# Five chained convolutions: another filling order for ScalarE and VectorE, and idle products on TensorE

## The diff under test

ScalarE's and VectorE's lists for the first steps are in another order, with `take` (input) apart from `distance`, and `front` apart from `round_half`. TensorE does products of the raw weights with themselves into banks 2 and 3 of the set that the next chunk clears: 16 after each of two roundings ahead of (0, 0), and 8 each ahead of (1, 0) and (1, 1). The queue of SyncE issues a load ahead of two stores instead of behind them.

```diff
+AHEAD = {(1, 0): 2, (1, 1): 2}
@@ sync
             for s in range(LAST + 2):
+                load(2 * s + 8)
                 store(s - 4, 0)
                 store(s - 4, 1)
-                load(2 * s + 8)
+                load(2 * s + 9)
                 store(s - 4, 2)
                 store(s - 4, 3)
-                load(2 * s + 9)
@@ tensor
+            def keep_warm(l, i, n):
+                wait_for_banks(l, i, 0)
+                wait_for_banks(l, i, 1)
+                for _ in range(n):
+                    for p in range(2):
+                        lanes = slice(HALF * p, HALF * (p + 1))
+                        for z in range(2):
+                            pe.matmul(psum[HALF * z:HALF * (z + 1), TURN[l, i] % 2, 2 + p, 0:WCOLS],
+                                      raw[lanes, 0:HALF], raw[lanes, :], start=True, stop=True, skip_group_check=True)
...
             pe.wait_ge(cleared, 1)
+            pe.wait_ge(w0_landed, 16)
+            pe.wait_ge(q_ready, 2)
+            keep_warm(0, 0, 4)
+            pe.wait_ge(q_ready, 3)
+            keep_warm(0, 0, 4)
             for s in range(-1, LAST + 1):
                 for l, i in order_of(s):
+                    if (l, i) in AHEAD:
+                        keep_warm(l, i, AHEAD[l, i])
                     conv(l, i)
@@ scalar
+            def take(u):
+                if u > len(PARTS):
+                    return
+                act.wait_ge(x_landed[(u - 1) % XBUFS], 16 * ((u - 1) // XBUFS + 1))
+                sign_and_magnitude(u)
...
             sign_and_magnitude(0)
             act.wait_ge(middle_ready, 1)
-            take_x(0)
+            distance(0)
+            take(1)
+            distance(1)
+            take(2)
+            take(3)
+            distance(2)
+            take(4)
+            distance(3)
             act.wait_ge(consts_landed, 64)
             act.activation(flat[:], ml[:, 1:2], ACT.Relu).then_inc(flat_ready, 1)
-            take_x(1)
-            take_x(2)
-
-            take_half(6)
-            act.wait_ge(consts_landed, 64)
+            distance(4)
+            take(5)
+            take(6)
+            distance(5)
             evacuate_aligned(0)
-            take_half(7)
+            take(7)
+            distance(6)
+            distance(7)
+            take(8)
             evacuate_shifted(1, 0)
-            take_half(8)
             evacuate_aligned(1)
+            distance(8)
             act.activation(absc[:, 0:1], scl[:, 0:1], ACT.Abs).then_inc(ln_step, 1)
             act.activation(absc[:, 1:2], scl[:, 1:2], ACT.Abs, scale=scl[:, 2:3]).then_inc(ln_step, 1)
-            take_half(9)
+            take(9)
             evacuate_shifted(1, 1)
-            take_half(10)
+            distance(9)
             evacuate_aligned(2)
+            take(10)
+            distance(10)
+            take(11)
...
@@ vector
             front(0)
+            back(0, wq[:], None)
             front(1)
-            back(0, wq[:], None)
-            posit_of(0)
-            posit_of(1)
+            round_half(0)
+            front(2)
+            front(3)
+            round_half(1)
+            front(4)
+            round_half(2)
+            round_half(3)
+            front(5)
+            front(6)
...
+            round_half(4)
+            front(7)
+            round_half(5)
+            round_half(6)
+            front(8)
+            round_half(7)
+            front(9)
...
+            round_half(8)
+            front(10)
             residual(0)
-            posit_half(9)
+            round_half(9)
+            front(11)
+            evacuate_band1(0)
+            front(12)
...
-            evacuate_band1(0)
-            posit_half(10)
+            round_half(10)
+            round_half(11)
             residual(1)
-            posit_half(11)
+            front(13)
+            evacuate_band1(1)
+            round_half(12)
+            front(14)
+            residual(2)
+            round_half(13)
+            front(15)
             dve.wait_ge(b_out_step, 2)
-
-            for s in range(3, LAST):
+            result(0)
+
+            for s in range(4, LAST):
```

More of the change, by code:

```diff
@@ L450, in distance @@
                                ).then_inc(dist_ready, 1)
+            def take(u):
[3 more added lines that the diff above has]
+                sign_and_magnitude(u)
             def take_half(k):
-                if k < len(PARTS):
-                    act.wait_ge(x_landed[k % XBUFS], 16 * (k // XBUFS + 1))
-                    sign_and_magnitude(k + 1)
+                take(k + 1)
                 if k <= len(PARTS):
@@ L535, in _ @@
                            bias=cst[:, C_ONE:C_ONE + 1]).then_inc(ln_step, 1)
-            take_half(11)
             evacuate_shifted(1, 2)
-            take_half(12)
+            take(12)
             evacuate_shifted(3, 0)
+            distance(11)
             evacuate_aligned(3)
+            distance(12)
             hidden(0)
-            take_half(13)
+            take(13)
             evacuate_shifted(1, 3)
-            take_half(14)
+            distance(13)
             evacuate_shifted(3, 1)
+            take(14)
             evacuate_aligned(4)
-            take_half(15)
+            distance(14)
+            take(15)
             hidden(1)
+            take(16)
+            distance(15)
             for s in range(4, LAST):
@@ L596, in back, with round_half @@
                 last.then_inc(q_ready, 1)
[L598 to L602, removed]
+            def round_half(k):
                 v, h = PARTS[k]
@@ L611, in posit_half @@
                      q[:, slots, 0:2 * PITCH] if r1 % RING_Q == 1 else None)
-            def posit_of(v):
-                posit_half(2 * v)
-                posit_half(2 * v + 1)
+            def posit_half(k):
+                if k >= len(PARTS):
+                    return
+                front(k + 2)
+                round_half(k)
             def evacuate_band1(i):
@@ L654, in _ @@
             front(0)
+            back(0, wq[:], None)
             front(1)
-            back(0, wq[:], None)
-            posit_of(0)
-            posit_of(1)
-            dve.wait_ge(ramp_ready, 1)
+            round_half(0)
[7 more added lines that the diff above has]
+            front(6)
             dve.wait_ge(consts_landed, 64)
-            for band in range(BANDS):
-                dve.tensor_scalar(logs[:, band, :], ramp[:], 1.0 if band else -1.0, cst[:, C_REL + band:C_REL + band + 1],
-                                  ALU.mult, ALU.add).then_inc(rel_step, 1)
             dve.tensor_tensor(b_out[:, 0:1], b[:, 4:5], ml[:, 2:3], ALU.add).then_inc(b_out_step, 1)
@@ L667, in _ @@
             dve.tensor_tensor(b_out[:, 1:2], b_out[:, 0:1], psum[:, 1, 0, 0:1], ALU.add).then_inc(b_out_step, 1)
+            round_half(4)
[5 more added lines that the diff above has]
+            front(9)
+            dve.wait_ge(ramp_ready, 1)
+            for band in range(BANDS):
+                dve.tensor_scalar(logs[:, band, :], ramp[:], 1.0 if band else -1.0, cst[:, C_REL + band:C_REL + band + 1],
+                                  ALU.mult, ALU.add).then_inc(rel_step, 1)
             dve.wait_ge(rel_step, 2)
             dve.tensor_scalar(logs[:], logs[:], 0.0, None, ALU.max).then_inc(rel_step, 1)
-            posit_of(2)
-            posit_of(3)
             dve.wait_ge(ln_step, 2)
@@ L674, in _ @@
                               ).then_inc(norm_step, 1)
-            posit_half(8)
+            round_half(8)
+            front(10)
             residual(0)
-            posit_half(9)
+            round_half(9)
+            front(11)
+            evacuate_band1(0)
+            front(12)
             dve.wait_ge(ln_step, 3)
```

## The program it belongs to

```python
def reference(x, ...):
    # layer 0: input and weights rounded to posit(8, 1), then the convolution
    xq, wq = positize(x, 8, 1), positize(W, 8, 1)
    x = conv(xq, wq) + b[None, :, None, None]
    # layers 1 and 2, each
    out = relu(conv(x, w1) + b1)
    x = conv(out, w2) + b2 + x
    # layer 3: a bias by position, through a small network
    nd = log(abs(c * rel) + 1.0) / (log(abs(c * pos) + 1.0) + EPS)
    h = relu(nd[..., None] * W1[0] + b1)
    x = x + (einsum('qkm,mh->qkh', h, W2) + b2).transpose(2, 0, 1)[None]
    return x
```

## Where the time went without the edit

| | before |
|---|---|
| time, median of 3 (range) | 474.17 us (473.93 to 474.3) |
| profiled execution | 473.82 us, span of its slowest core 472.0 us |
| busy: PE, ScalarE, VectorE, GpSimd | 422.7, 306.6, 281.6, 75.8 us |
| granted clock of TensorE, mean of core 5 | 0.987 |
| matmuls | 7624 |

### Its profile

How to read it: one execution, slowest core, us unless ns; L and a number is a source line. 1 busy time by engine, 2 the same in 40 slices (tenths; PEclk the granted TensorE clock), 3 DMA queues, 4 the chain that set the end, 5 groups by cost and what they waited for, 6 DMA issues and landing times.

```text
span 472.0 us, 16850 instructions; the slowest of 8 cores (469.6 to 472.0 us)
## 1 busy us (share of the span) xinstructions
PE 422.7 (90%) x7624; PEld 164.8 (35%) x7624; DVE 281.6 (60%) x514; ACT 306.6 (65%) x469; POOL 75.8 (16%) x154
## 2 busy tenths in 40 slices
PE   0037679799999999999999999999999999999995
PEld 0012223233343334333344333333433334343351
DVE  3996717695677493949485667749393614142524
ACT  6995697998295876768593949587666253334520
POOL 0001022212230004120401033000412040112010
PEclk9999599999999999999999999999999999999999
DMA  8741210000706052331506060605020110202104
GB/s 209 248 132 47 91 46 3 1 3 3 179 5 180 3 99 85 70 113 46 138 21 163 1 181 3 178 5 132 30 90 3 46 48 21 73 10 83 65 30 179
DMA packets 15623, 36.17 MB, mean 77 GB/s; under 512 B 2240, under 2 KB 3008, under 8 KB 15552
## 3 DMA queue, kind: packets, MB, share of 16 engines
q1 hardware_dynamic: 15552, 35.10, 25.6%
HBM read 18.31 MB, written 16.78 MB: 74 GB/s over the span
## 4 chain that ended last, share of the span: by engine, by line
PE 87%; ACT 6%; DVE 2%; issue 2%; DMA 1%; POOL 1%; SPq 0%; ACTq 0%; DVEq 0%; POOLq 0%
PE psum L330 51%; PE psum L348 32%; PE psum L311 4%; ACT sgn L435 1%; ACT low L439 1%; ACT t L472 1%; ACT dist L449 1%; DMA x_in<-in_x 1%; ACT mag L431 1%; DVE o L649 1%; ACT t L484 0%; POOL t L745 0%; DVE t L623 0%; DVE mag L584 0%; DVE big L581 0%
## 5 line engine op out<-in xcount | busy, mean ns | idle before, releaser
L330 PE MATMUL psum<-t,w 64*64 64x512 f32 (+1 forms) x2112 | 234.6, 588 | 1.0 <-POOL t L745 1.0
L348 PE MATMUL psum<-t,w 32*32 32x512 f32 (+2 forms) x4224 | 152.7, 598 | 15.6 <-ACT t L472 6.6
L484 ACT ACTIVATE t<-psum,b 128x2048 f32<-128x2048 f32 (+35 forms) x50 | 53.3, 1098 | 129.4 <-PE psum L330 70.2
L330 PEld LDWEIGHTS psum<-t,w 64*64 64x64 f32 x2112 | 77.6, 133 | 153.4 <-issue 148.9
L348 PEld LDWEIGHTS psum<-t,w 32*32 32x32 f32 x4224 | 68.0, 104 | 88.9 <-issue 63.1
L504 ACT ACTIVATE hid<-logs,ml,norm 128x64 f32<-128x64 f32 (+31 forms) x256 | 89.4, 446 | 5.7 <-PE psum L330 5.7
L719 POOL TENSOR_SCALAR t<-t,cst 128x4 f32<-128x4 f32 (+2 forms) x100 | 34.8, 372 | 291.2 <-ACT t L484 220.6
L649 DVE SCALAR_TENSOR_TENSOR o<-psum,b_out,t 128x256 f32<-128x256 f32 (+31 forms) x126 | 51.4, 480 | 34.1 <-PE psum L330 18.9
L633 DVE SCALAR_TENSOR_TENSOR t<-psum,b,t 128x512 f32<-128x512 f32 x64 | 43.6, 743 | 30.2 <-PE psum L330 15.6
L623 DVE TENSOR_SCALAR t<-psum,b 128x1024 f32<-128x1024 f32 (+17 forms) x25 | 22.2, 912 | 64.5 <-PE psum L330 36.8
L449 ACT ACTIVATE dist<-exps,middle 128x1032 uint16<-128x1032 uint16 (+2 forms) x35 | 38.2, 1092 | 3.0 <-DVE exps L569 3.0
(11 more groups left out here) (40 smaller groups left out, 142.1 us busy)
## 6 DMA issues: line engine op xcount, KB each, us to landing
out<-o SPq DMA_DIRECT2D x64, 256.0 KB, 4.3
x_in<-in_x SPq DMA_DIRECT2D x28, 516.0 KB, 6.6
x_in<-in_x SPq DMA_DIRECT2D x6, 387.0 KB, 6.3
w<-in_w SPq DMA_DIRECT2D x4, 192.0 KB, 7.5
raw<-in_w SPq DMA_DIRECT2D x1, 192.0 KB, 2.5
cst<-in_const SPq DMA_DIRECT2D x1, 130.5 KB, 5.2
scl<-in_scalars SPq DMA_DIRECT2D x1, 1.5 KB, 5.1
ml<-in_mlp SPq DMA_DIRECT2D x1, 1.5 KB, 5.0
```

The lines of the kernel that those rows point to most:

```text
L330: mm = pe.matmul(put[HALF * z:HALF * (z + 1), 2 * band + p, lo:lo + n], big_w[lanes, band, dx], cols(src, lanes, 2 * band + z), start=begi ...
L348: mm = pe.matmul(put[at:at + QUAD, 2 * band + p, lo:lo + n], small_w[lanes, band, dx], cols(src, lanes, 2 * band + z), start=begin and dx ...
L484: a = act.activation(t[l][:, slots, PITCH + at:PITCH + at + m], banks(l, i)[:, slots, off:off + m], ACT.Relu, bias=b[:, l:l + 1])
```

## Timing with the edit

New time over old: 0.9698, so faster.

| | before | after |
|---|---|---|
| time, median of 4 (range) | 474.05 us (473.44 to 474.3) | 459.62 us (459.32 to 459.71) |
| ratio to before, 95% interval | | 0.9698 (0.9683 to 0.9713) |
| profiled execution, span of its slowest core | 473.82, 472.0 us | 459.68, 457.9 us |
| spans of the eight cores | 469.6 to 472.0 us | 455.1 to 457.9 us |
| busy: PE, ScalarE, VectorE, GpSimd | 422.7, 306.6, 281.6, 75.8 us | 426.3, 306.3, 284.8, 76.3 us |

A forecast was written before the change was run, and what follows sets the result against it. TensorE, once fed, was taken to set the time. Gains of 8.9 us, 2.5 us and the later waits made 14.5 us, less 1.5 for handoffs: 13, so 461.0 us, range 457.5 to 466.0.

The forecast's parts named there:

- the end gets whatever the start gives: Whole kernel: TensorE is busy for 344.00 us from 96 to 440 us, so time saved at the start reaches the end.
- input work of 4.0 us between two evacuations: ScalarE, before layer 1's second chunk: 4.0 us of TensorE's 6.64 us wait is input work, removed by joining the evacuations.
- The wait of 3.22 us ahead of the second chunk of layer 2: TensorE, before layer 2's second chunk: this wait and one of 1.0 us mostly go too.
- they themselves run inside waits and delay nothing: TensorE's useless products at the start: they fit inside existing waits and cost no time.
- The clock's part: Layer 1's two chunks: if useless products keep TensorE fast, each is some 2.5 us shorter, 1.7 in the rows read.
- the 8.9 us by which the second starts earlier: Layer 1's second chunk: starts at 42 us in place of 50.87, including 2.5 us from the first chunk.
- named this as possible: Layer 1's first chunk: may still start slow, as almost 4 us of idling stay ahead of it.
- laid out: Old durations in the new order: first chunk starts at about 24.8 us, layer 1's chunks at 31.3 and 42.
- the waits behind it: TensorE after layer 1's second chunk: the waits of 1.0 and 3.22 us mostly go, counted as 3.1 us.
- handoffs: Start of the kernel: 1.5 us taken off the gain for handoffs that the layout leaves out.
- TensorE stays fast behind a wait of 3.22 us: Small products behind this wait, read from one core's rows: 64 of them take 2.35 us.

## Review

### Why the prediction was nearly right

The kernel was forecast at 461.0 us and took 459.62; the gain forecast was 13 us and the measured one 14.4.

**The main cause is the order of ScalarE's and VectorE's lists.** With the new order and no useless products the kernel took 462.46 us: 11.6 of the 14.4 us. (SyncE's queue was in its new order too, in which a load overtakes stores; its first store comes at 107.72 us in the kernel after, too late to act on the start.) TensorE counts as busy for all of the 344 us from 96 to 440 us in both kernels, so nearly all is decided at the start, and the second chunk of layer 2 starts 14.39 us earlier (85.82 to 71.43 us, on the slowest core of each).

**The premise that the end gets whatever the start gives held only within 1.6 us.** That 14.39 us is so close to the measured 14.4 is a balance. Behind that point the new order adds a wait of 1.27 us at 84.35 us, for VectorE's evacuation of layer 2, in front of which VectorE's list now has one more rounding of a half; no run takes it away. Against this, the kernel before loses 0.9 us at 104.43 us, in a group of 64 small products that takes 3.28 us, while VectorE's half of an evacuation runs up to 105.45 us, and 2.40 us after; and about 0.5 us near 308 us, whose cause stays open.

**One placement is a large part of it.** The forecast was that input work of 4.0 us between two evacuations held up the second chunk of layer 1. Putting that work behind the second evacuation, and nothing else, brought the kernel before down by 3.6 us, to 470.58. With a distance and input work put between them in the finished kernel it took 467.25 us, 7.6 us more. Of these, 1.91 us come from how this was put back (the distance first, which then waits for VectorE; the kernel before had the input work first). Some 2.8 us are slow products: with 6.36 us of wait the useless products ahead of it no longer help, and 64 small products take 4.08 us, not 2.34, on the slowest core.

**The wait of 3.22 us ahead of the second chunk of layer 2 went, as forecast, though the forecast gave no reason for it.** It was a crossing of two lists: ScalarE's evacuation stood behind a distance, the distance waited for VectorE's exponents, and these stood behind VectorE's half of the same evacuation. Moving this one distance, on top of the first placement, brought 3.6 us more (470.58 to 466.96). The remaining 4.5 us of the order (466.96 to 462.46) were not taken apart by a run; the traces show 2.3 us of them in the first chunk's start, which is 23.9 us on the mean of the eight cores with the order alone, and 26.2 with only the two placements moved.

**The step that failed: "they themselves run inside waits and delay nothing".** VectorE's rounding for the first chunk ended at 24.97 us, but the 32 useless products ahead of it (two instructions each) ran from 19.14 to 26.35 us, and the chunk began at 26.18, where the forecast had 24.8. They come this late for two reasons. The first half of them waits for VectorE's second rounding, which ends at 18.52 us, and for a tiny product ahead of them in TensorE's list, whose value from ScalarE was moved from 12.46 to 18.68 us; this product accounts for 0.6 us at most (18.52 to 19.14). And the useless products were slow themselves: 20 instructions took 3.48 us from 19.14 us on, and 32 took 2.99 us from 22.39 us on. The 1.2 us were given back at once: the chunk's large products took 1.04 us in place of 1.92, and its small ones 0.65 in place of 1.08. So the products at the start bring nothing by themselves: with the new order and these alone the kernel took 462.45 us, as without any.

**The clock's part was sized right for one chunk and not for the other.** The forecast had 2.5 us for each of the two chunks of layer 1, and counted 5.0. On top of the order, the products are worth 2.8 us (462.46 to 459.62); without the order nothing (ratio 0.9990, interval 0.9979 to 1.0001), as 4.32 us of idling follow them there. Of the two chunks the second became 2.8 us shorter. The first, whose 2.5 us the forecast put into the 8.9 us by which the second starts earlier, became only 0.9 us shorter on the slowest core (8.26 to 7.39 us up to the next chunk): it is still partly slow there (3.19 us for 64 small products, 4.44 for the large ones). The forecast had named this as possible and counted the 2.5 us all the same. Of the 1.6 us by which the second chunk starts later than laid out (43.55 us, not 42), 0.5 us are there at the first chunk's start (31.79, not 31.3), and 1.1 us come between the two, where these slow products stand.

**The terms of the sum were off by more than the sum.** The forecast had 8.9 us at the start of layer 1's second chunk, 2.5 us in that chunk and 3.1 us for the waits behind it, 14.5 in all, less 1.5 us for handoffs. Between the slowest cores the three came out at 7.3 us (50.87 to 43.55), 2.8 us (8.54 to 5.75 us up to the next chunk) and 4.3 us (26.41 to 22.13 us from there to the second chunk of layer 2). The first chunk and the second of layer 1 had been laid out for 24.8 and 42 us and started at 26.18 and 43.55. So 1.6 us were missing in the first term and 1.5 us more came in the other two, and the gain of 14.4 us meets the layout's 14.5 by luck. The forecast of 13 us was short by about the 1.5 us that it had allowed for handoffs.

**One row was taken for the rule.** The forecast read from one core that TensorE stays fast behind a wait of 3.22 us (2.35 us for 64 products). On four of the other seven cores of the same execution the same products took 3.12 to 3.83 us behind the same wait. The Trainium skill, page "TensorE: Matmul & The Clock Gate", section "What's actually happening", says that the array runs at half its clock by default and is released by recent activity, and adds that the number of slow products differs from run to run of one kernel. The traces agree with the first as far as they go: 4.08 us for 64 products behind 6.64 us of wait, 2.34 behind 1.50. For the second they show the same spread between the cores of one execution: one or the other behind equal waits.

### What to carry to other kernels

When two engines pass work to and fro in fixed lists, look at each wait of the bottleneck engine, and at what stands in the releaser's list between its last input and the release: a piece of later work there, or a distance that waits for an engine which itself waits for the bottleneck, is worth about its length, slow products behind the wait included: here 3.6 us for 4.0 us of input work, and 3.6 us for a wait of 3.22 us. Shorten the waits first; products that keep the clock up pay only when the real work follows them closely (0.43 us here, against 4.32 us where they paid nothing), and they can delay it, as by 1.2 us in front of the first chunk. After a new order, look for the waits that it adds, as the one of 1.27 us here. Where the time is the slowest of eight cores, ask of each core how its clock went, since one core's row may be the lucky one.

### What was not expected of the hardware

The same wait, in the same kernel and execution, leaves TensorE fast on one core and slow on another. With the order alone, four cores waited 2.7 us ahead of the second chunk of layer 1 and then took 2.34 us for 64 small products, while others took 3.65 to 4.08; behind 3.22 us, cores of the kernel before took 2.35 to 3.83 us. Ahead of the first chunk of layer 1 in the kernel after, the four cores with 1.67 to 2.15 us of idling behind the useless products took 2.33 us, and the four with 2.20 to 2.53 us took 3.2. That is no border to build on: with a distance and input work put between ScalarE's two evacuations, a core with 2.40 us there was fast (2.33 us) and one with 2.13 us slow (3.12). Ahead of the second, where little follows them, all eight cores take 2.34 us, and its four executions lie within 0.4 us (459.32 to 459.71), against 1.8 us for three with the order alone (461.98 to 463.75).

The two levels are seen in the times of equal products more surely than in the granted clock: on core 5 of the kernel before, the window from 27.0 to 34.3 us is given at 1.00, and its 16 large products took 1.92 us, where the same number took 1.04 us at 42.60 us. The same holds for the useless products in front of the first chunk on core 6 of the kernel after: from 19.14 to 21.70 us the clock is given at 1.00, and they run at about half the pace that they have from 22.39 us on.
